# Scale and ids as small packets turned on chip, a halved first weight slice, other warm-ups, and a new order of the first tiles

### What does this kernel compute?

```
# x: 128 x 32 x 512, ids: 128; W: 512 x 512, Wr: 8 x 512, A: 8 x 16 x 512, B: 8 x 512 x 16, sign: 512 x 512, scale: scalar
base    = einsum('btd,od->bto', x, W)
logits  = einsum('btd,ed->bte', x, Wr) + one_hot(ids, 8)[:, None, :] * 5.0
topw, topi = top_k(logits, 2)
gates   = sum(one_hot(topi, 8) * softmax(topw)[..., None], axis=-2)
h       = einsum('btd,erd->bter', x, A)
cond    = base + 2.0 * einsum('bter,bte,eor->bto', h, gates, B)
out     = x + einsum('bsi,io->bso', cond, sign) * softplus(scale)
```

### What was edited?

- The scale no longer goes to 128 partitions as 128 small writes: it goes to partitions 0, 32, 64 and 96 of a zeroed column, is added across a zeroed 128 x 32 tile and transposed in 32 x 32 blocks, so that column 0 holds it everywhere. Its transfer is issued behind the second slice of W. The ids go as four rows of 32 to the same partitions and are transposed in the same way.
- The first slice is worked in halves: two w_hi instructions of two chunks each, two sign_hi instructions of 256 columns each, and eight matmuls of 256 columns in place of four of 512.
- 19 warm-ups in place of 18, on the constant bf16 1.0 that the preamble writes; they wait for no memset of VectorE.
- The last slice of sign is issued by the SyncE queue behind W, and not by ScalarE; the table load behind ScalarE's issues has one issue less ahead of it. Exp and Ln of softplus move to behind slice 2, and VectorE's part of it between w_lo slices 1, 2 and 3; the high and low parts of B move ahead of those of the head.
- In step 1, VectorE gates tile 0 first and then does low_b2 and the transposition of tile 3. Before, low_b2 stood in step 0 ahead of the logits of tile 0, and the transposition of tile 3 between top and max_index.

```diff
@@ -42,7 +42,8 @@
     Y0 = D // 2
     BANKS = ((0, 0, HEAD + Y0), (1, HEAD + Y0, WIDE))
     assert BATCH == P and ER == P and D % (NQ * Q) == 0 and HEAD + Y0 <= 512 and O == KC * P
-    WARM_UPS = 18
+    WARM_UPS = 19
+    HALF = D // 2
     EARLY = 1
     S3 = 3
 
@@ -70,8 +71,11 @@
         at = sb("at", [P, NQ, KC, Q])
         wrt = sb("wrt", [P, KC, Q])
         b_in = sb("b_in", [P, OC, E, R])
-        ids_in = sb("ids_in", [P, 1], INT32)
-        scale_in = sb("scale_in", [P, 1])
+        id_rows = sb("id_rows", [P, Q], INT32)
+        ids_in = sb("ids_in", [P, Q], INT32)
+        scale_rows = sb("scale_rows", [P, 1])
+        scale_spread = sb("scale_spread", [P, Q])
+        scale_in = sb("scale_in", [P, Q])
 
         w_hi = sb("w_hi", [P, OC, KC, NQ, Q], FP32R)
         w_lo = sb("w_lo", [P, OC, KC, NQ, Q], FP32R)
@@ -85,8 +89,6 @@
         b2_hi = sb("b2_hi", [P, D], FP32R)
         b2_lo = sb("b2_lo", [P, D], FP32R)
 
-        warm_words = sb("warm_words", [P, P])
-        warm = warm_words[:, :].bitcast(BF16)
         ident = sb("ident", [P, P])
         eye = sb("eye", [P, KC, D])
         expert_no_int = sb("expert_no_int", [P, E], INT32)
...
...
@@ -241,8 +246,11 @@
 
             for j in range(OC):
                 sp_eng.dma_start(w_in[:, j, :], w_load[:, j, :]).then_inc(w_loaded[j], 16)
+                if j == 1:
+                    sp_eng.wait_ge(rows_zeroed, 2)
+                    sp_eng.dma_start(scale_rows[0:P:Q, :], scale.partition_broadcast(NQ)).then_inc(scale_loaded, 16)
+            sp_eng.dma_start(sign_in[:, OC - 1, :], sign_load[:, OC - 1, :]).then_inc(sign_loaded[OC - 1], 16)
             load(0, 0, 0)
-            sp_eng.dma_start(scale_in[:, :], scale.partition_broadcast(P)).then_inc(scale_loaded, 16)
             for i in range(NQ):
                 sp_eng.dma_start(a_in[Q * i:Q * i + Q, :, :], a_load[i, :, :, :]).then_inc(a_loaded, 16)
 
@@ -304,10 +312,10 @@
 
             low_x(0, 0, 0)
 
-            pool.wait_ge(ids_loaded, 16)
+            pool.wait_ge(ids_turned, 1)
             pool.wait_ge(experts_numbered, 1)
             nc.gpsimd.tensor_copy(expert_no[:, :], expert_no_int[:, :]).then_inc(ids_cast, 1)
-            nc.gpsimd.tensor_copy(lang[:, :], ids_in[:, :]).then_inc(ids_cast, 1)
+            nc.gpsimd.tensor_copy(lang[:, :], ids_in[:, 0:1]).then_inc(ids_cast, 1)
             pool.wait_ge(ids_cast, 2)
             nc.gpsimd.tensor_scalar(bias[:, :], expert_no[:, :], lang[:, 0:1], LANG_BIAS,
                                     ALU.is_equal, ALU.mult).then_inc(bias_made, 1)
@@ -326,18 +334,28 @@
         @block.scalar
         def _(act):
 
-            for j in range(OC):
+            for j in range(OC - 1):
                 act.dma_start(sign_in[:, j, :], sign_load[:, j, :]).then_inc(sign_loaded[j], 16)
 
             nc.scalar.preload_act_table_set("natural_log_exp_and_others")
             for j in range(OC):
                 act.wait_ge(w_loaded[j], 16)
-                nc.scalar.activation(w_hi[:, j, :, :, :],
-                                     w_in[:, j, :].rearrange("p (i k a) -> p k i a", i=NQ, k=KC),
-                                     ACT.Copy).then_inc(w_hi_made, 1)
+                w_parts = w_in[:, j, :].rearrange("p (i k a) -> p k i a", i=NQ, k=KC)
+                if j == 0:
+                    nc.scalar.activation(w_hi[:, 0, 0:2, :, :], w_parts[:, 0:2, :, :], ACT.Copy)\
+                        .then_inc(first_half_made, 1)
+                    nc.scalar.activation(w_hi[:, 0, 2:KC, :, :], w_parts[:, 2:KC, :, :], ACT.Copy)\
+                        .then_inc(w_hi_made, 1)
+                else:
+                    nc.scalar.activation(w_hi[:, j, :, :, :], w_parts, ACT.Copy).then_inc(w_hi_made, 1)
                 if j >= EARLY:
                     act.wait_ge(sign_loaded[j], 16)
                     nc.scalar.activation(sign_hi[:, j, :], sign_in[:, j, :], ACT.Copy).then_inc(sign_hi_made, 1)
+                if j == 2:
+                    act.wait_ge(neg_abs_made, 1)
+                    nc.scalar.activation(exp_neg[:, :], sp[:, 0:1], ACT.Exp).then_inc(exp_neg_made, 1)
+                    act.wait_ge(exp_neg_made, 1)
+                    nc.scalar.activation(ln_one[:, :], exp_neg[:, :], ACT.Ln, bias=1.0).then_inc(ln_one_made, 1)
 
             def high_x(q, r, d, first=False):
                 n = slot(r, d)
@@ -349,22 +367,19 @@
                                      xt[n][:, :, :, :], ACT.Copy).then_inc(xt_hi_made, 1)
 
             act.wait_ge(wr_zeroed, 1)
+            act.wait_ge(rows_zeroed, 1)
             for i in range(NQ):
                 act.dma_start(wr_in[Q * i:Q * i + E, :], wr_load[i, :, :]).then_inc(wr_loaded, 16)
-            act.dma_start(ids_in[:, :], lang_ids.rearrange("(p a) -> p a", a=1)).then_inc(ids_loaded, 16)
-            act.wait_ge(neg_abs_made, 1)
-            nc.scalar.activation(exp_neg[:, :], sp[:, 0:1], ACT.Exp).then_inc(exp_neg_made, 1)
-            act.wait_ge(exp_neg_made, 1)
-            nc.scalar.activation(ln_one[:, :], exp_neg[:, :], ACT.Ln, bias=1.0).then_inc(ln_one_made, 1)
+            act.dma_start(id_rows[0:P:Q, :], lang_ids.rearrange("(g b) -> g b", g=NQ)).then_inc(ids_loaded, 16)
             high_x(0, 0, 0, first=True)
+            act.wait_ge(b_loaded, 16 * OC)
+            nc.scalar.activation(b_hi[:, :, :, :], b_in[:, :, :, :],
+                                 ACT.Copy).then_inc(b_hi_made, 1)
             act.wait_ge(head_turned, 1)
             nc.scalar.activation(wide_hi[:, :, E:HEAD].rearrange("p j (g b) -> p g j b", g=NQ), at[:, :, :, :],
                                  ACT.Copy).then_inc(head_hi_made, 1)
             act.wait_ge(head_turned, 2)
             nc.scalar.activation(wide_hi[:, :, 0:E], wrt[:, :, 0:E], ACT.Copy).then_inc(head_hi_made, 1)
-            act.wait_ge(b_loaded, 16 * OC)
-            nc.scalar.activation(b_hi[:, :, :, :], b_in[:, :, :, :],
-                                 ACT.Copy).then_inc(b_hi_made, 1)
             for k in range(KC):
                 act.wait_ge(m_full_made, k + 1)
                 nc.scalar.activation(wide_hi[:, k, HEAD:WIDE], m_full[:, k, :], ACT.Copy).then_inc(m_hi_made, 1)
@@ -411,7 +426,9 @@
                 ins.then_inc(vec_done, 1)
                 dve.wait_ge(vec_done, chain[0])
 
-            nc.vector.memset(warm_words[:, :], 0.0).then_inc(warm_zeroed, 1)
+            nc.vector.memset(id_rows[:, :], 0).then_inc(rows_zeroed, 1)
+            nc.vector.memset(scale_rows[:, :], 0.0).then_inc(rows_zeroed, 1)
+            nc.vector.memset(scale_spread[:, :], 0.0).then_inc(rows_zeroed, 1)
             nc.vector.memset(ident[:, :], 0.0).then_inc(zeroed, 1)
             nc.vector.memset(wr_in[:, :], 0.0).then_inc(wr_zeroed, 1)
             nc.vector.memset(eye[:, :, :], 0.0).then_inc(zeroed, 1)
@@ -434,15 +451,17 @@
 
             for j in range(EARLY):
                 dve.wait_ge(sign_loaded[j], 16)
-                nc.vector.tensor_copy(sign_hi[:, j, :], sign_in[:, j, :]).then_inc(early_sign_hi_made, 1)
+                nc.vector.tensor_copy(sign_hi[:, j, 0:HALF], sign_in[:, j, 0:HALF]).then_inc(first_sign_made, 1)
+                nc.vector.tensor_copy(sign_hi[:, j, HALF:D], sign_in[:, j, HALF:D]).then_inc(early_sign_hi_made, 1)
                 low_w(j)
-            for j in range(EARLY, OC):
-                low_w(j)
-
+            low_w(1)
             dve.wait_ge(scale_loaded, 16)
-            nc.vector.tensor_scalar(sp[:, 0:1], scale_in[:, :], -1.0, scale_in[:, 0:1], ALU.mult, ALU.min)\
+            dve.wait_ge(rows_zeroed, 3)
+            link(nc.vector.tensor_scalar(scale_spread[:, :], scale_spread[:, :], scale_rows[:, 0:1], None, ALU.add))
+            link(nc.vector.transpose(scale_in[:, :], scale_spread[:, :]))
+            nc.vector.tensor_scalar(sp[:, 0:1], scale_in[:, 0:1], -1.0, scale_in[:, 0:1], ALU.mult, ALU.min)\
                 .then_inc(neg_abs_made, 1)
-            turn_x(0, 0, 0, first=True)
+            low_w(2)
 
             dve.wait_ge(exp_neg_made, 1)
             link(nc.vector.tensor_scalar(sp[:, 1:2], exp_neg[:, :], 1.0, None, ALU.add))
@@ -453,15 +472,19 @@
             dve.wait_ge(ln_one_made, 1)
             link(nc.vector.tensor_scalar(sp[:, 5:6], sp[:, 2:3], 0.0, ln_one[:, 0:1], ALU.is_equal, ALU.add))
             link(nc.vector.tensor_scalar(sp[:, 6:7], sp[:, 5:6], sp[:, 4:5], exp_neg[:, 0:1], ALU.mult, ALU.mult))
-            link(nc.vector.tensor_scalar(sp[:, 10:11], scale_in[:, :], 0.0, sp[:, 6:7], ALU.max, ALU.add))
+            link(nc.vector.tensor_scalar(sp[:, 10:11], scale_in[:, 0:1], 0.0, sp[:, 6:7], ALU.max, ALU.add))
             nc.vector.tensor_scalar(sp[:, 11:12], sp[:, 10:11], SCALING, None, ALU.mult).then_inc(softplus_made, 1)
             softplus = sp[:, 10:11]
+            low_w(3)
+            turn_x(0, 0, 0, first=True)
 
             dve.wait_ge(a_loaded, 16 * NQ)
             nc.vector.transpose(at[:, :, :, :].rearrange("p g j b -> p (g j b)"),
```

(40 more changed lines are left out.)

### What does the profiler show before the change?

The page is one execution under the profiler, slowest core; times in us unless marked ns, Lnnn a source line. Parts: engine busy times, 40 slices in busy tenths (PEclk is TensorE's granted clock), DMA queues, the critical chain, the costliest instruction groups (busy, mean ns, idle before and its releaser), DMA issues.

```text
span 162.8 us, 3711 instructions
## 1 busy us (share of the span) xinstructions
PE 158.3 (97%) x1070; PEld 153.8 (94%) x1070; DVE 97.6 (60%) x416; ACT 66.0 (41%) x177; POOL 52.1 (32%) x50
## 2 busy tenths in 40 slices
PE   7999998999999999999999999999999999999993
PEld 5788897999999999999999999999999999999992
DVE  5689997555556665554554555556665555455741
ACT  3654722434344333344444343344333344443440
POOL 2994453332222233333333322222333333333000
PEclk9999999999999999999999999999999999999998
DMA  4996323424333333334333333333333333111113
GB/s 170 380 146 136 90 82 101 131 70 146 105 122 114 124 119 115 124 129 129 129 129 127 104 101 117 112 121 123 113 123 120 128 129 129 64 64 64 68 66 129
DMA packets 29431, 19.51 MB, mean 120 GB/s; under 512 B 7248, under 2 KB 24432, under 8 KB 29424
## 3 DMA queue, kind: packets, MB, share of 16 engines
q1 hardware_dynamic: 28496, 18.23, 36.5%
q10 hardware_dynamic: 928, 1.20, 2.0%
HBM read 11.03 MB, written 8.39 MB: 119 GB/s over the span
## 4 chain that ended last, share of the span: by engine, by line
PE 90%; DVE 7%; issue 1%; ACT 0%; DVEq 0%
PE pair L643 66%; PE pair L679 14%; PE p_b L577 2%; PE p_ht L686 2%; PE pair L589 2%; DVE m_full L470 2%; PE pair L596 2%; PE pair L603 2%; DVE xt L432 1%; DVE wide_lo L476 1%; DVE gate L547 1%; DVE b_lo L501 0%; DVE b_lo L487 0%; DVE wide_lo L483 0%; ACT y L395 0%
## 5 line engine op out<-in xcount | busy, mean ns | idle before, releaser
L300 POOL TENSOR_TENSOR xt_lo<-xt,xt_hi 128x512 fp32r<-128x512 f32 x32 | 41.6, 1299 | 91.5 <-ACT xt_hi L348 91.5
L643 PE MATMUL pair<-wide_hi,xt_hi 128*128 128x392 f32 (+1 forms) x248 | 60.8, 321 | 0.0
L643 PE MATMUL pair<-wide_hi,xt_lo 128*128 128x392 f32 (+1 forms) x248 | 58.3, 311 | 0.0
L643 PE MATMUL pair<-wide_lo,xt_hi 128*128 128x392 f32 (+1 forms) x248 | 58.3, 311 | 0.0
L643 PEld LDWEIGHTS pair<-wide_hi,xt_lo 128*128 128x128 f32 x248 | 38.6, 188 | 0.0
L643 PEld LDWEIGHTS pair<-wide_lo,xt_hi 128*128 128x128 f32 x248 | 38.5, 188 | 0.0
L643 PEld LDWEIGHTS pair<-wide_hi,xt_hi 128*128 128x128 f32 x248 | 38.3, 189 | 0.1
L394 ACT ACTIVATE y<-pair 128x256 f32<-128x256 f32 x31 | 11.9, 384 | 44.3 <-PE pair L679 44.3
L516 DVE TENSOR_TENSOR logits<-pair,bias 128x8 f32<-128x8 f32 x32 | 5.3, 165 | 35.7 <-PE pair L643 35.7
L432 DVE STREAM_TRANSPOSE xt<-x_in 128x512 f32<-128x512 f32 x32 | 22.7, 710 | 3.7 <-DVE top L524 3.2
L348 ACT ACTIVATE xt_hi<-xt 128x512 fp32r<-128x512 f32 x32 | 20.3, 633 | 2.8 <-DVE xt L432 2.8
(11 more groups left out here) (82 smaller groups left out, 142.0 us busy)
## 6 DMA issues: line engine op xcount, KB each, us to landing
x_in<-in_x SPq DMA_DIRECT2D x128, 64.0 KB, 1.9
out<-y SPq DMA_DIRECT2D x31, 256.0 KB, 2.1
sign_in<-in_L_ffn_sign ACTq DMA_DIRECT2D x4, 256.0 KB, 5.1
w_in<-in_L_cond_W SPq DMA_DIRECT2D x4, 256.0 KB, 4.9
a_in<-in_L_cond_A SPq DMA_DIRECT2D x4, 64.0 KB, 5.1
b_in<-in_L_cond_B SPq DMA_DIRECT2D x4, 64.0 KB, 4.2
out<-y SPq DMA_DIRECT2D x1, 128.0 KB, 1.7
out<-y ACTq DMA_DIRECT2D x1, 128.0 KB, 1.8
```

The costliest lines, as they stand in the source:

```text
L300: nc.gpsimd.tensor_tensor(xt_lo[n][:, :, :].rearrange("p j (g b) -> p g j b", g=NQ), xt[n][:, :, :, :], xt_hi[n][:, :, :].bitcast(FP32).re ...
L643: last = nc.tensor.matmul(pair[n][bank][:, at0:at0 + hi - lo], l[:, k, :], w[:, k, lo:hi], start=(opens and k == 0 and l is xt_hi[n] and w ...
```

### How fast was the old version?

| | before |
|---|---|
| time, median of 3 (us) | 164.6 (164.39 to 165.2) |
| time of the profiled execution (us) | 164.64 |
| its span (us) | 162.8 |
| TensorE busy in the span | 158.3 us (97%) |
| VectorE busy | 97.6 us (60%) |
| ScalarE busy | 66.0 us (41%) |
| GpSimd busy | 52.1 us (32%) |
| granted TensorE clock, mean | 0.997 |

### What did the forecast say?

The prediction took TensorE to bound the kernel, with matmuls back to back from about 1 us. It summed 164.6 - 0.7 (gating hole) - 0.1 (front) = 163.8 us, with a range of 163.4 to 164.4 us.

### Did it help?

Run time stayed within half a per cent, down by 0.46%.

| | before | after |
|---|---|---|
| median, us | 164.70 (22 runs, 164.22 to 165.92) | 164.18 (22 runs, 163.97 to 164.46) |
| ratio to before | | 0.9954, 95% interval 0.9938 to 0.9970 |
| profiled execution, its span | 164.64, 162.8 | 164.46, 162.6 |
| TensorE / VectorE busy, us | 158.3 / 97.6 | 158.9 / 99.4 |

The changed kernel is 0.5 us faster by medians and 0.46% (0.76 us) by the ratio, and its times spread over 0.5 us where those of before spread over 1.7.

A forecast was written before the change was run, and what follows sets the result against it.

The forecast's parts named there:

- a hole of 0.67 us in TensorE: TensorE's wait from 26.10 to 26.77 for tile 0's gated h; the new gating order closes it all, -0.7 us.
- what is pushed back: Work postponed behind tile 0's gating, low_b2 and tile 3; claimed to be needed two or more microseconds later.
- The long gate: Tile 0's gate on VectorE, noted at 1.26 us against 0.23 one tile later; no separate gain given.
- The front: Setup start: earlier warm-ups and halves bring the first matmul to 4.9 to 5.0 from 5.08; -0.1 us, 0 to -0.2 likely.
- The reason given for the loss: Setup's first slice: w_lo, which ended at 5.63 before, ends some 0.1 us later, so little of the earlier start survives.
- the small packets, the softplus chain and the moved sign slice were never waited for: 0: Scale and id transfers, softplus operations and sign's last slice, all in the setup: claimed to change the time by 0.
- engines with slack: Claim that the rest of the change, beyond TensorE's earlier work and second hole, sits on engines with time to spare.
- the forecast of 0.8: The whole kernel's forecast gain: -0.7 us from the gating hole and -0.1 us from the front.
- The strongest way to the other side: Setup: first w_lo takes 1.17 us beside GpSimd, late scale holds low parts: 165.5 us; slower by over 0.5% got 0.06.

### Why was the prediction right, and where it was not?

**The gain is the gating order.** The forecast was that ordering tile 0's gating ahead of low_b2 and of a transposition closes a hole of 0.67 us in TensorE, for 0.7 us. That is what happened, and it is the main cause of the measured outcome. From the first matmul of tile 1 to the second half of tile 2, the four traced kernels with the old order take 7.05, 7.05, 7.05 and 7.04 us and the four with the new one 6.37, 6.38, 6.37 and 6.39: some 0.67 us less. With the gating order alone the kernel took 163.78 us against 164.80 (ratio 0.9942); with everything else and the old gating it took 164.99 against 164.88 (ratio 0.9997).

**That 0.7 came out so well is in part luck.** The forecast took the hole as the 0.67 us that the list of waits gives, counted from the modelled end of the matmul ahead, and put what is pushed back at nothing, as needed two or more microseconds later. By the starts of the matmuls the hole was 0.82 us: from tile 1 to the transposition of h 4.39 us before and 3.57 after. And the postponed work was not free: ScalarE made the high part of h behind that of tile 3, which waited for the postponed transposition, and so began it 1.23 us behind the transposition of h instead of 0.36. The low part of h comes behind the high one, and the matmul behind the first LoRA product came 2.80 us behind the transposition of h instead of 2.66. 0.82 less 0.14 is 0.68; the two errors cancel.

**The long gate was not removed, and did not hurt.** In the hole of before, the gate took 1.26 us beside a GpSimd subtraction, against 0.23 a tile later. The forecast named it beside the two operations that it removes, but counted only on those (0.63 and 0.69). It is not removed: after the change `second` is held 1.11 us by such a subtraction. The gain held because 1.3 us of other work (low_b2 and a transposition) had gone from in front, and h was still ready 0.6 us early. The Trainium skill, "SBUF — State Buffer", section "Who interferes with whom", says that VectorE and GpSimd share a port pair, and that of two operations that both use it the first holds it for its whole length; the trace agrees: `second` starts at 23.98 inside GpSimd's 23.78 to 25.07 and ends 0.02 us behind it.

**The front was worth nothing.** The forecast gave 0.1 us to the earlier warm-ups and the halved first slice. The first matmul came 0.38 us sooner (4.70 against 5.08), more than was forecast, and the next group began at 6.11 against 6.08. The reason given for the loss, the low part of W being late by 0.1 us, is not what happened: it ended at 5.56, sooner than the 5.63 of before. In that execution what took it back is TensorE's pace: the first four half-width matmuls ran at 0.22 us per 256 columns, the others at 0.12. In two other traces with the same front, that next group did start early, at 5.90 and 5.85, and TensorE then lost 0.57 and 0.35 us ahead of tile 1, 0.43 and 0.33 of it waiting for VectorE's last low part of the folded weights. With the earlier warm-ups and the halved first slice as the only change the kernel stood at a ratio of 0.9999 (0.9982 to 1.0017).

**The step that failed is "the small packets, the softplus chain and the moved sign slice were never waited for: 0".** All parts but the gating order together came to 0 within 0.2% (ratio 0.9997, 0.9980 to 1.0014), but that 0 is made of terms that are not zero. First, the forecast put this work on engines with slack and counted no cost. VectorE got 1.27 + 0.21 + 0.17 us of new work for spreading and turning; its idle time took that up (the first fold of the weights began at 14.36 against 14.30 before), and nothing was left: from 7.2 to 22.4 us VectorE no longer waited. So the new place of B's low part, beside a GpSimd subtraction, went straight through: it took 1.07 us instead of 0.68, the last low part of the folded weights came at 22.42, TensorE waited for it, and tile 1 began at 22.86 against 22.38. With B's parts put back alone, this wait was gone from the trace, but the median (164.25) was not lower, so what the setup costs in a typical execution is not explained by this one operation, and stays open. Second, the transfer to 128 partitions was sometimes waited for: in the trace with the front as the only change VectorE waited 0.63 us for it, and tile 1 began at 22.77. Third, what 128 small writes cost depends on the place in the queue: with the old transfers at the changed places, slice 2 of W was used 1.4 us later and the time was 165.36 us, 0.39% above before instead of 0.46% below.

So 163.8 us was 0.4 us too low against the median of 164.18: 0.1 for the front, and the rest for a setup that ends 0.1 to 0.5 us later than in the trace of before (tile 1 began at 22.50, 22.67 and 22.86 in the three traces with the new transfers and the new front, against 22.38). A part of this is hidden in the kernel before, whose executions spread from 164.2 to 165.9, so that the ratio of all runs (0.9954, 0.76 us) is close to the forecast of 0.8 and the medians (0.52 us) are not. The strongest way to the other side, a first w_lo of 1.17 us beside GpSimd and a late scale, did not come true: that w_lo took 0.77 us, as before. Open: how much of the spread of before is the scale's landing and how much the moment at which TensorE's pace doubles. With the scale's issue moved ahead of x the median fell from 164.88 to 164.48 (ratio 0.9983, 0.9964 to 1.0001), and in one execution with the gating order alone a late doubling cost 0.85 us; both exist, and their shares were not separated. Also open: whether the rest of the change costs anything. By medians the gating order alone was 0.4 us faster than the full change (163.78 of six runs against 164.18 of 22), by ratios 0.1%, within their intervals.

### What carries over to other kernels?

The short wait of a bound engine is found in its list of waits, but its price is read from the starts of its instructions (0.82 us here, where the list says 0.67), less what the postponed work holds up next (0.14). When a transfer is shrunk by giving another engine work to do, add up that engine's idle time on the way: VectorE's 1.6 us of waits for w_hi and 0.22 us ahead of the first fold took in nearly all of 1.7 us of new work, and the next small delay, 0.4 us of one subtraction, reached TensorE. A wait that is absent in one trace may be there in the next execution: a transfer that lands 0.2 us ahead of its use belongs in the sum.

### What did the runs show of the hardware?

- The pace of TensorE doubles at a moment that differs between executions of nearly the same start. The second group of the first slice began at 5.83, 5.85, 5.90, 6.11 and 6.33 us in five traces with the earlier warm-ups, and at 5.95, 6.08 and 6.93 in three with the later ones, at a granted clock that reads 1.00 throughout. By the spacing of single matmuls it doubled within the warm-ups, at about 4.4 us, in one trace, and not before 6.9 in another. Starting the warm-ups 0.28 us sooner did not move the doubling ahead in the trace of the changed kernel.
- 128 writes of 4 bytes of one transfer took 5.6 to 6.8 us from issue to landing in five traces, while those of 256 KB in the same traces took 4.5 to 5.6 (medians; one took 7.6). Where they stood ahead of the last two slices of W, the first of these was late by 1.4 us, and the DMA engines moved 23 GB/s between 5 and 6 us, against 340 to 399 in the seven other traces.
- VectorE operations on 8 or 32 columns took 1.1 to 1.3 us beside a GpSimd subtraction (the spreading add of 32 columns 1.27, in the changed kernel, `second` 1.11, the gate 1.26), while one of a single column in the same stretch (denom, at 23.91) took 0.15.
